# Reordered constants, a longer first list of upper blocks, tables over two turns, and norm groups of four, in an attention and expert kernel

## The diff under test

In five parts. (1) GpSimd makes the head mask, the identity and the other mask first and the long zero fills last, and `fill_lower` and `fill_upper` wait until the first xT_lo is written; VectorE starts when the masks stand and makes the folding's operand before the counting constants. (2) TensorE takes the folding of router rows out of the preamble and does it between the first query and the first key projection; it starts the turns when two of the four projections are split, and waits for the other two before their use; VectorE splits the projections ahead of the router's copies. (3) The ten steps of the early tables are spread over two turns, six in the first and four in the second. (4) `AHEAD` goes from 6 to 10. (5) The groups of the upper norm are of four tiles where six were used: 20 groups in place of 17.

```diff
-CONSTANTS = 8
+CONSTANTS = 9
...
-AHEAD = 6
+AHEAD = 10
...
-NORM_SIZES = (2, 2) + (4,) * 3 + (6,) * 6 + (4, 4, 3, 3, 2, 2)
+NORM_SIZES = (2, 2) + (4,) * 14 + (3, 3, 2, 2)
...
-QUICK = (0, 1, 14, 15, 16)
+QUICK = (0, 1, 17, 18, 19)
@@ -599,9 +599,21 @@
         @block.gpsimd
         def _(pool):

+            nc.gpsimd.memset(head_mask[:, :, :], 1.0).then_inc(c_pool, 1)
             nc.gpsimd.memset(ident[:, :], 0.0).then_inc(c_pool, 1)
             nc.gpsimd.memset(before[:, :], 1.0).then_inc(c_pool, 1)
-            nc.gpsimd.memset(head_mask[:, :, :], 1.0).then_inc(c_pool, 1)
+            pool.wait_ge(c_pool, 3)
+            nc.gpsimd.affine_select(out=head_mask[:, :, :], in_=head_mask[:, :, :], compare_op=ALU.is_ge, fill=0.0,
+                                    base=0, pattern=[[-HEAD_DIM, HEADS], [0, HEAD_DIM]],
+                                    channel_multiplier=1).then_inc(c_pool, 1)
+            nc.gpsimd.affine_select(out=ident[:, :], in_=ident[:, :], compare_op=ALU.not_equal, fill=1.0,
+                                    base=0, pattern=[[-1, P]], channel_multiplier=1).then_inc(c_pool, 1)
+            pool.wait_ge(c_pool, 5)
+            nc.gpsimd.affine_select(out=head_mask[:, :, :], in_=head_mask[:, :, :], compare_op=ALU.is_ge, fill=0.0,
+                                    base=HEAD_DIM - 1, pattern=[[HEAD_DIM, HEADS], [0, HEAD_DIM]],
+                                    channel_multiplier=-1).then_inc(c_pool, 1)
+            nc.gpsimd.affine_select(out=before[:, :], in_=before[:, :], compare_op=ALU.is_gt, fill=0.0,
+                                    base=0, pattern=[[1, P]], channel_multiplier=-1).then_inc(c_pool, 1)
...
-            nc.gpsimd.memset(bias_split[:, :, :, :], 0.0)
-            nc.gpsimd.memset(bias_row[:, :, :], 0.0)
-            pool.wait_ge(c_pool, 3)
...
-            pool.wait_ge(c_pool, 6)
-            nc.gpsimd.affine_select(out=head_mask[:, :, :], in_=head_mask[:, :, :], compare_op=ALU.is_ge, fill=0.0,
-                                    base=HEAD_DIM - 1, pattern=[[HEAD_DIM, HEADS], [0, HEAD_DIM]],
-                                    channel_multiplier=-1).then_inc(c_pool, 1)
...
             nc.gpsimd.iota(blk_i[:, :], [[1, PAIRS]], 0, 0).then_inc(c_pool, 1)
-
+            nc.gpsimd.memset(bias_row[:, :, :], 0.0)
+            nc.gpsimd.memset(bias_split[:, :, :, :], 0.0).then_inc(c_pool, 1)
+
+            pool.wait_ge(dv_xT, 1)
             nc.gpsimd.memset(fill_lower[:, :, :], 0.0).then_inc(c_pool, 1)
             nc.gpsimd.memset(fill_upper[:, :], 0.0).then_inc(c_pool, 1)
-            pool.wait_ge(c_pool, 10)
@@ -934,9 +935,16 @@
         @block.vector
         def _(dve):

-            dve.wait_ge(c_pool, 8)
+            dve.wait_ge(c_pool, 6)
             hm = head_mask[:, :, :].rearrange("p h d -> p (h d)")
             nc.vector.tensor_scalar(neg_half_sum[:, :], hm, -0.5 / HEAD_DIM, None, ALU.mult).then_inc(c_dve, 1)
+            nc.vector.tensor_copy(kv_den[:, 0, DIM:DIM + HEADS], head_mask[:, :, 0]).then_inc(c_dve, 1)
+            nc.vector.tensor_copy(kv_den[:, 1, DIM:DIM + HEADS], head_mask[:, :, 0]).then_inc(c_dve, 1)
+            nc.vector.tensor_scalar(center[:, :], ident[:, :], 1.0 / DIM, None, ALU.subtract).then_inc(c_fold, 1)
+            dve.wait_ge(fold_in, 16)
+            nc.vector.scalar_tensor_tensor(blk_r[:, :], r_s[:, :], float(HEAD_DIM) ** -0.5, hm,
+                                           ALU.mult, ALU.mult).then_inc(c_dve, 1)
+            dve.wait_ge(c_pool, 9)
...
-            nc.vector.tensor_copy(kv_den[:, 0, DIM:DIM + HEADS], head_mask[:, :, 0]).then_inc(c_dve, 1)
-            nc.vector.tensor_copy(kv_den[:, 1, DIM:DIM + HEADS], head_mask[:, :, 0]).then_inc(c_dve, 1)
-            nc.vector.tensor_scalar(center[:, :], ident[:, :], 1.0 / DIM, None, ALU.subtract).then_inc(c_fold, 1)
-            dve.wait_ge(fold_in, 16)
-            nc.vector.scalar_tensor_tensor(blk_r[:, :], r_s[:, :], float(HEAD_DIM) ** -0.5, hm,
-                                           ALU.mult, ALU.mult).then_inc(c_dve, 1)
...
             def turn(i, par):
                 n, a, b, c, d = i + 1, i, i - 1, i - 2, i - 3
-                tables = i == EARLY_GROUPS + 2
+                tables = {EARLY_GROUPS + 2: 0, EARLY_GROUPS + 3: 6}.get(i)
                 if live(d):
                     variance(d)
                 if live(a):
                     low_queries(a)
-                if tables:
-                    early_step(0)
+                if tables is not None:
+                    early_step(tables + 0)
                 if live(c):
                     residual(c)
-                if tables:
-                    early_step(1)
+                if tables is not None:
+                    early_step(tables + 1)
                 if live(d):
                     shift_and_gaps(d, gap8_norm[:, :, :])
...
-                if tables:
-                    early_step(2)
+                if tables is not None:
+                    early_step(tables + 2)
...
-                if tables:
-                    early_step(3)
                 if live(c):
                     largest(c)
...
                 if live(b):
                     attend(b)
-                if tables:
-                    early_step(7)
+                if tables is not None:
+                    early_step(tables + 3)
...
-                if tables:
-                    early_step(8)
+                if tables == 0:
+                    early_step(tables + 4)
                 if live(c):
                     take_places(c)
                     pick_slots(c)
-                if tables:
-                    early_step(9)
+                if tables == 0:
+                    early_step(tables + 5)
...
-            dve.wait_ge(pe_fold, 1)
-            nc.vector.tensor_copy(wv_ext[:, DIM:WIDE], B[6][:, 0:EXPERTS])
-            nc.vector.tensor_copy(wo_rows[:, :], B[6][:, P:2 * P])
-            nc.vector.tensor_copy(bo_cols[:, :], B[6][:, 2 * P:3 * P]).then_inc(c_fold, 1)
             dve.wait_ge(c_act, 1)
             nc.vector.tensor_tensor(proj_lo[:, Q:K + 1, :], rest_s[:, 0:2 * DIM].rearrange("p (n d) -> p n d", n=2),
                                     proj_hi[:, Q:K + 1, :].bitcast(F32), ALU.subtract).then_inc(c_dve, 1)
@@ -1340,6 +1330,10 @@
...
+            dve.wait_ge(pe_fold, 1)
+            nc.vector.tensor_copy(wv_ext[:, DIM:WIDE], B[6][:, 0:EXPERTS])
+            nc.vector.tensor_copy(wo_rows[:, :], B[6][:, P:2 * P])
+            nc.vector.tensor_copy(bo_cols[:, :], B[6][:, 2 * P:3 * P]).then_inc(c_fold, 1)
@@ -1658,16 +1652,27 @@
                     mm = nc.tensor.transpose(B[3][:, t * P:(t + 1) * P], k_feat[:, t * P:(t + 1) * P], ident[:, :])
                 mm.then_inc(pe_kT, 1)

+            def fold_router_rows():
+                pe.wait_ge(c_fold, 2)
+                nc.tensor.matmul(B[6][:, 3 * P:3 * P + EXPERTS], wo_rows[:, :], wv_ext[:, DIM:WIDE], start=True, stop=True)
+                nc.tensor.matmul(B[6][:, 3 * P + EXPERTS:3 * P + 2 * EXPERTS], bo_cols[:, :], wv_ext[:, DIM:WIDE],
+                                 start=True, stop=True).then_inc(pe_fold, 1)
+
             def queries_keys(a, par):
                 pe.wait_ge(dv_xT, a + 1)
                 if not first(a):
                     pe.wait_ge(ac_fq, a)
                 project(1, par, Q).then_inc(pe_q, 1)
+                if first(a):
+                    fold_router_rows()
                 if not first(a):
                     pe.wait_ge(ac_fk, a)
                 project(2, par, K).then_inc(pe_k, 1)

             def queries_and_values(a, par):
+                if first(a):
+                    pe.wait_ge(c_act, 5)
+                    pe.wait_ge(c_dve, CONSTANTS + 3)
                 pe.wait_ge(ac_sq, 2 * a + 1)
                 project(1, par, QR, stop=False)
-            pe.wait_ge(c_pool, 4)
+            pe.wait_ge(c_pool, 5)
             turn(-1, 1)

-            pe.wait_ge(c_dve, CONSTANTS + 1)
+            pe.wait_ge(c_dve, 4)
             nc.tensor.matmul(B[4][:, 0:P], wq_s[:, :], blk_r[:, :], start=True, stop=True)
...
-            pe.wait_ge(c_fold, 2)
-            nc.tensor.matmul(B[6][:, 3 * P:3 * P + EXPERTS], wo_rows[:, :], wv_ext[:, DIM:WIDE], start=True, stop=True)
-            nc.tensor.matmul(B[6][:, 3 * P + EXPERTS:3 * P + 2 * EXPERTS], bo_cols[:, :], wv_ext[:, DIM:WIDE],
-                             start=True, stop=True).then_inc(pe_fold, 1)
-            pe.wait_ge(c_act, 5)
-            pe.wait_ge(c_dve, CONSTANTS + 4)
+            pe.wait_ge(c_act, 1)
+            pe.wait_ge(c_dve, CONSTANTS + 1)
```

More of the change, by code:

```diff
@@ L614, in _ @@
             nc.gpsimd.memset(ones8[:, :], 1.0)
-            nc.gpsimd.memset(bias_split[:, :, :, :], 0.0)
-            nc.gpsimd.memset(bias_row[:, :, :], 0.0)
-            pool.wait_ge(c_pool, 3)
[L618 to L621, removed]
-            nc.gpsimd.affine_select(out=head_mask[:, :, :], in_=head_mask[:, :, :], compare_op=ALU.is_ge, fill=0.0,
```

(21 more changed lines are left out.)

## The computation

```python
def _L0_attn_ref(x, Wq, bq, Wk, bk, Wv, bv, Wo, bo, R):
    def _feature_map(x, R):
        x = x / math.sqrt(HEAD_DIM)                       # HEAD_DIM = 8, 16 heads
        proj = jnp.einsum('bhnd,dm->bhnm', x, R)
        sq_norm = jnp.sum(x * x, axis=-1, keepdims=True)
        return jnp.exp(proj - 0.5 * sq_norm)
    q = split_heads(x @ Wq.T + bq)
    k = split_heads(x @ Wk.T + bk)
    v = split_heads(x @ Wv.T + bv)
    q_prime, k_prime = _feature_map(q, R), _feature_map(k, R)
    kv = jnp.einsum('bhnd,bhne->bhde', k_prime, v)
    z = 1.0 / (jnp.sum(q_prime, axis=-1) + 1e-08)
    out = jnp.einsum('bhnd,bhde,bhn->bhne', q_prime, kv, z)
    return out.transpose(0, 2, 1, 3).reshape(b, n, DIM) @ Wo.T + bo

def _L0_ffn_ref(x, router_w, w13, w2):                    # 8 experts, each token goes to 2
    probs = jax.nn.softmax(jnp.einsum('bsh,eh->bse', x, router_w), axis=-1)
    weights, indices = jax.lax.top_k(probs, 2)
    weights = weights / (weights.sum(axis=-1, keepdims=True) + 1e-6)
    gate, up = jnp.split(jnp.einsum('bsh,ehi->bsei', x, w13), 2, axis=-1)
    y = jnp.einsum('bsei,eih->bseh', _silu(gate) * up, w2)
    y_sel = jnp.take_along_axis(y, indices[..., None], axis=2)
    return (y_sel * weights[..., None]).sum(axis=2)

x = L0_attn_x                                             # 32 x 256 x 128, float32
x = _layernorm(x + _L0_attn_ref(x, ...), axis=-1)
x = _layernorm(x + _L0_ffn_ref(x, ...), axis=-1)
```

## Where the time went without the edit

| what | value |
|---|---|
| time, median of 3 runs | 400.22 us (399.24 to 402.39) |
| the profiled execution: its own time, its span | 400.43 us, 398.7 us |
| busy, share of the span | PE 89%, DVE 81%, ACT 76%, POOL 57% |
| an ordinary attention turn, the chain's attn (L1068) to the next | 128.12 to 138.00 us |
| transfer in the chain, x_in | 28.21 us, for 9.48 us |
| GpSimd's last scatters of the lower visit start at (each follows the one before) | 280.61, 281.87, 283.14 us |
| 317 to 346 us, 29.00 us: busy | PE 29.00, DVE 27.31, ACT 28.64, POOL 20.26 us |
| granted TensorE clock, mean of the span; 275 to 291 us; 291 to 317 us | 0.973; 1.00; 0.93 |
| GpSimd's last output scatter in the chain starts at | 389.09 us |

### Profiler output for the unedited kernel

One profiled execution on the slowest core, in us unless ns is written; L12 is line 12 of the kernel. 1 busy time (PEld: TensorE's weight loads), 2 busy tenths in 40 slices (PEclk: granted clock), 3 DMA queues, 4 the chain that ended last, 5 costly groups with the idle time before them and its releaser, 6 DMA issues.

```text
span 398.7 us, 9682 instructions
## 1 busy us (share of the span) xinstructions
PE 356.2 (89%) x2624; PEld 316.4 (79%) x2624; DVE 321.6 (81%) x1653; ACT 302.0 (76%) x681; POOL 226.4 (57%) x251
## 2 busy tenths in 40 slices
PE   3899999999999999999998999999989999999800
PEld 3668888888888878798888999887989999978600
DVE  3666999999999999988997866665889999999940
ACT  3587888888888887897786886564859999897710
POOL 5000355555555554557767777777434767777771
PEclk9999999999999999999999999999989999999955
DMA  7395611122121223711255765336397553111110
GB/s 287 115 311 196 146 63 52 53 53 60 51 59 60 58 67 81 190 43 68 89 164 158 217 171 162 109 109 222 119 321 239 155 148 109 54 55 49 38 41 0
DMA packets 39970, 47.25 MB, mean 119 GB/s; under 512 B 5667, under 2 KB 35238, under 8 KB 39664
## 3 DMA queue, kind: packets, MB, share of 16 engines
q1 hardware_dynamic: 32272, 28.80, 25.3%
q0 software_dynamic: 7648, 17.85, 12.9%
HBM read 26.18 MB, written 20.84 MB: 118 GB/s over the span
## 4 chain that ended last, share of the span: by engine, by line
PE 37%; DVE 32%; ACT 13%; issue 6%; DMA 5%; POOL 3%; SPq 1%; POOLq 0%; ACTq 0%; DVEq 0%
PE bank L1603 10%; PE bank L1802 8%; PE bank L1566 4%; PE bank L1610 3%; DMA x_in<-in_x 2%; DVE attn L1068 2%; DVE resid L989 2%; PE bank L1587 2%; DVE idx L1042 2%; ACT w_s L917 2%; PE bank L1709 2%; ACT q_sq L740 2%; DVE k_sq_lo L1104 2%; ACT q_sq_hi L742 2%; DVE zrec L1065 2%
## 5 line engine op out<-in xcount | busy, mean ns | idle before, releaser
L651 POOL DMA_INDIRECT lower_rows<-rows_now x64 | 67.7, 1057 | 60.9 <-ACT rows_now L719 41.0
L694 POOL DMA_INDIRECT out<-w_s,to_token x70 | 68.5, 978 | 37.5 <-ACT w_s L917 22.2
L1603 PE MATMUL bank<-blk_xT_hi,xT_hi 128*128 128x256 f32 x208 | 63.4, 305 | 0.5 <-issue 0.3
L850 ACT ACTIVATE silu_g<-bank 128x512 f32<-128x512 f32 (+1 forms) x88 | 44.6, 506 | 21.5 <-PE bank L1610 14.7
L1603 PE MATMUL bank<-blk_xT_hi,xT_lo 128*128 128x256 f32 x208 | 59.0, 284 | 0.0
L1603 PE MATMUL bank<-blk_xT_lo,xT_hi 128*128 128x256 f32 x208 | 58.8, 283 | 0.0
L1802 PE MATMUL bank<-w_s,hidden 128*128 x416 | 56.5, 280 | 2.4 <-DVE blk_in L1385 1.0
L1802 PEld LDWEIGHTS bank<-w_s,hidden 128*128 128x128 f32 x416 | 50.9, 193 | 4.6 <-issue 4.3
L1375 DVE TENSOR_TENSOR hidden<-silu_g,bank 128x512 f32<-128x512 f32 x52 | 35.7, 686 | 16.0 <-PE bank L1603 11.1
L671 POOL DMA_INDIRECT upper_rows<-x_all x40 | 38.4, 959 | 12.2 <-issue 9.1
L644 POOL TENSOR_TENSOR rstd<-var_eps,minus_half 128x4 f32<-128x4 f32 x16 | 17.0, 1064 | 43.3 <-DVE var_eps L978 39.4
(11 more groups left out here) (272 smaller groups left out, 1012.1 us busy)
## 6 DMA issues: line engine op xcount, KB each, us to landing
x_in<-in_x SPq DMA_DIRECT2D x16, 256.0 KB
x_all<-in_x SPq DMA_DIRECT2D x16, 256.0 KB, 5.7
blk_in<-upper_rows SPq DMA_DIRECT2D x13, 260.0 KB, 4.6
x_all<-upper_rows SPq DMA_DIRECT2D x13, 260.0 KB, 3.3
w_s<-in_w SPq DMA_DIRECT2D x1, 2048.0 KB, 9.3
blk_in<-lower_rows SPq DMA_DIRECT2D x14, 132.0 KB, 2.8
x_all<-upper_rows SPq DMA_DIRECT2D x14, 130.0 KB, 2.1
upper_rows<-fill_upper SPq DMA_DIRECT2D x13, 130.0 KB, 4.4
```

The source lines that it names most:

```text
L651: pool.indirect_dma_start(out=lower_rows[:, :], out_offset=bass.IndirectOffsetOnAxis(ap=rows_now[:, d % 2, t, SLOT_NOW:SLOT_NOW + 1].bitca ...
L694: pool.indirect_dma_start(out=out_rows_v[:, :], out_offset=bass.IndirectOffsetOnAxis(ap=to_token[:, s:s + 1], axis=0), in_=out_rows[:, s % ...
L850: nc.scalar.activation(silu_g[:, p, 0:wide], B[GATE_BANKS[p]][:, 0:wide], ACT.Silu).then_inc(d_silu, 1)
L1603: mm = nc.tensor.matmul(B[bank][:, c * PAIR:(c + 1) * PAIR], weights[:, p, cols], rows[:, p, :], start=(n == 0), stop=(n == 2))
```

## On the chip

The edit saved 1.2% of the run time.

| | before | changed | ratio, 95% interval |
|---|---|---|---|
| median | 399.95 us (4 runs, 399.24 to 402.39) | 395.37 us (4 runs, 394.84 to 396.91) | 0.988 [0.984, 0.992] |
| the same two, beside each other once more | 399.51 us (16 runs) | 395.78 us (9 runs) | 0.991 [0.988, 0.995] |
| span of the profiled execution | 398.7 us | 393.7 us | |
| busy DVE; ACT; POOL | 321.6; 302.0; 226.4 us | 322.2; 300.5; 226.5 us | |

A forecast was written before the change was run, and what follows sets the result against it. Bounds: a chain of constants, folding and first projections; then nearly full TensorE, ScalarE and VectorE; finally GpSimd's scatter queue. 1.3 + 0.3 + 0 + 1.7 = 3.3 us, from 400.2 to about 397.0 us; range 392.8 to 401.2.

The forecast's parts named there:

- within 1%: Whole kernel: the case that its time stays within 1% of the kernel before, chance 0.53; faster by over 1% had 0.42.
- the beginning: Kernel start: masks first lets folding matmuls begin about 2.5 us sooner, bias chain still 2.75 us; 1.3 us gained.
- the tables: Turns with early tables: one lasts 10.8 us where 9.9 is ordinary; two turns sharing the steps gain 0.3 us.
- the groups of four: Upper visit: close GpSimd's 2.65 us gap at the first six, but add 33 VectorE operations; 1.7 us gained.
- the list: Upper visit's loads: ten ahead remove 4.6 us, waiting for more stores costs about 3.4 plus slow start; net 0.

## Looking back

### Why the prediction was right, and where its terms were off

The forecast was 397.0 us, range 392.8 to 401.2, with "within 1%" as the likelier side; measured are 395.37 us, faster by 1.2%, and by 0.9% in the second comparison, so that the side is left open. The direction and the range held, and so did the ranking of the parts. The forecast sum of 3.3 us is 1.3 us short of the first comparison and 0.4 of the second, whose interval (2.2 to 4.7 us) holds it. Of the 5.0 us by which the profiled pair differs, 1.5 are the beginning, 0.3 the tables, 2.3 the groups of four, and 0.9 stand mostly behind two transfers that were slower in the trace before, which none of the five parts accounts for.

**Main cause.** The largest part is a wait of GpSimd's that the groups of four removed. In the upper visit GpSimd scatters one finished tile of 128 rows every 1.283 us (0.98 busy and 0.30 between), and TensorE's pair blocks give two tiles every 2.53 us, so the scatters have no slack: a tile that is ready late delays the end by the whole wait. The first tile of the first group of six was such a tile: a wait of 2.65 us ahead of tile 16, never made up. With groups of four alone the wait fell to the usual 0.30 us, the scatters from tile 4 to the last took 83.5 us in place of 85.7, and the kernel with this part alone was 0.4% faster, 397.2 us beside 398.8. With two groups of six put back into the changed kernel the wait was 2.64 us again and the scatters took 85.8 us. In all eight traces it is one of these two lengths: 83.4 to 83.5 us without a six, 85.7 to 85.8 with one. What the other parts bring is read from traces: the runs of single parts (1.6 us this one, 0.6 the beginning, 0.1 the list) don't add up to the whole 3.7 us, though their intervals leave room for it.

**The groups of four: right in mechanism; what was taken off for VectorE did not come (1.7 us forecast, 2.32 us in the trace, 1.6 us measured alone).** The forecast took 0.7 us off, as 33 more VectorE operations would not fit into 1.7 free us. They fitted: busy VectorE from 317 to 346 us went up from 27.31 to 28.62 us of 29.00 (28.57 us from 314.3 to 343.3, the same work 2.7 us earlier), and the blocks kept their step (the seventh to the last pair block: 48.08 us before, 48.09 after). The windows of the changed kernel (each engine's busy us, number of instructions; clock, DMA):

```profile
317.00:346.00 29.00, 28.67 (x246) 28.22 (x245) 28.62 (x167) 27.89 (x68) 21.99 (x24) 1.00 0.36 107
346.00:370.00 24.00, 23.29 (x152) 19.16 (x151) 23.38 (x144) 18.59 (x64) 18.21 (x20) 1.00 0.15 45
```

The columns are PE, PEld, DVE, ACT and POOL: with VectorE (the third) at 28.62 of 29.00 and 23.38 of 24.00, little of the room is left. At the end the queue of scatters behind the last normalized tile is almost used up as well: the last scatter starts at 384.07 us, 1.7 us after the end of ScalarE's last tile (381.51 + 0.88); before it was 4.6 us (389.09 against 383.61 + 0.88).

**The beginning: right in mechanism and in size for this pair of traces (1.3 us forecast, 1.5 us there), but uneven.** As forecast, the folding matmuls came 2.9 us sooner (4.60 against 7.50 us; 2.5 were forecast), and the bias chain (VectorE's copies and casts that split the bias row in parts), unchanged in length at 2.76 us, let through only 1.5 us. The lead of 2.0 us in the later turns has 0.5 us more from the wait for the transfer of the fourth group of tokens, which was longer in the one trace of the kernel before than in all others, with the old beginning too. What was missed is that the gain isn't there in every execution. In three of the six traces with the new beginning TensorE's matmuls run at half their speed until the first values, which takes 1.6 us back (5.12 us in place of 3.52 from the queries' low part to the second transposes), and in one of them 1.4 us more behind that. With the old beginning one trace of two lost 0.7 us in the same way. Alone, the new beginning took 398.3 us beside 398.8, not told from no change.

**The list: right.** The forecast was that TensorE's stall for the upper blocks behind the first six loads, which the longer list removes (2.85 us, and about 1.8 us at the lower clock), would be paid for at the start of the visit by waiting for two more stores. Of the 2.85 us TensorE is idle for 2.3 (1.93 and 0.36); the stall shows in the sixth and seventh upper block, which start 5.74 and 3.64 us after the ones before them where 2.53 is usual, 4.3 us in all. The payment came as well: the first load waits 2.7 us longer relative to the lower visit, the first upper block runs at the lower clock (2.50 us in place of 1.68), and at the seventh block the changed kernel is 2.69 us ahead, against 2.65 us at the end of the lower visit. With the list of six put back, the changed kernel took 395.87 us; with ten 395.78.

**The tables: right in size.** For the steps spread over two turns 0.3 us were forecast, and 0.27 us are read from the two turns; no run took this part alone.

The trace has 0.4 us more between the tables and the end of the lower visit that none of the parts accounts for; it stands behind a load of lower_rows that lands 0.3 us sooner (3.16 us in place of 3.45; 2.73 to 3.75 us in five of the other traces), and is left open.

### What to carry to other kernels

- When an engine with little busy share (GpSimd: 57%) sends items at a fixed pace equal to the rate at which they are made, look for the last gap in its row of starts: everything behind the gap is late by its length, and here one badly sized group cost the row as much as six.
- A longer list of early work also waits for more of what it depends on; add up the wait at its start before counting the stall that it removes behind it.
- Compare the lengths of stretches between two events, not only the total, when the beginning of a kernel wanders between executions, here by 2 us.

### What was not expected of the hardware

- TensorE's speed at the beginning. Matmuls on 512 columns follow each other every 0.43 us in the first projections and every 0.23 us later, and the moment of the switch wanders: around 12 us in one trace, behind 17 us in others of the same order of work. In the run with the new beginning alone the profile shows a granted clock of 1.00 from 14 to 17 us, as it does in the one where the switch came early, so that column doesn't tell the two apart; the durations do. Why it comes late isn't settled.
- VectorE slow beside a GpSimd fill. In the kernel before, VectorE's first instruction, on 128 columns, took 1.88 us, and the next, a cast of 8 columns, 1.75 us; both end just behind GpSimd's fills:

```profile
4.43 1.64 POOL L634 MEMSET fill_lower<- 128x1848 f32 x1
4.52 1.88 DVE L939 TENSOR_SCALAR neg_half_sum<-head_mask 128x128 fp32r<-128x128 f32 x1 [4.52 <-POOL blk_i L632]
4.66 1.75 DVE L940 CAST iota_e<-iota_ei 128x8 f32<-128x8 int32 x1
...
6.00 0.32 POOL L635 MEMSET fill_upper<- 128x260 f32 x1
```

In the changed kernel the same fill runs from 6.71 to 8.35 us, and a subtraction of two SBUF operands, 256 columns wide, passes in the middle of it at its usual 0.4 us:

```profile
6.71 1.64 POOL L635 MEMSET fill_lower<- 128x1848 f32 x1 [2.20 <-DVE xT_lo L1155]
...
7.85 0.42 DVE L1326 TENSOR_TENSOR proj_lo<-rest_s,proj_hi 128x256 fp32r<-128x256 f32 x1 [1.19 <-ACT proj_hi L832]
```

The Trainium skill, page "SBUF — State Buffer", section "SBUF: two separate sides", says that VectorE and GpSimd share one pair of ports under an exclusive lock, which a VectorE operation takes in a mode that uses two ports, and one with two SBUF inputs only against a GpSimd operation that reads SBUF. Both readings are in keeping with it: the one-input operations took 1.88 and 1.75 us, and the two-input one ran its 0.42 us beside a fill that only writes. That the first two ran in a two-port mode isn't shown by any run, and the cast may only have stood behind the operation ahead of it.
